# Second edge layer woven between outer products, masks of the message passes doubled in PSUM

## The edit

`group` is no longer a step of its own. Behind every second outer product (t = 1, 3, 5, 7) TensorE issues four matmuls of the second edge layer for the previous pair of steps, so that its 32 matmuls are spread over two steps; the last pair's are issued at the end of the pass by a new function, `last_group`. `fold` and `store` come four steps late in place of three and stand first in a step, and the copy of the layer's sums comes two steps late. `ps_pj` has one PSUM bank in place of two. The other bank holds `mask_ps`: in the message passes VectorE writes each step's mask a second time, there, and the spreads read their mask operand from it in place of SBUF. The mask in SBUF is still built, for the row sums.

```diff
--- before.py
+++ after.py
@@ -575,12 +575,13 @@
     GT = 16 * TC
     with phase(nc, "idx_a", "idx_b", "idx_c", "idx_d", "gath_a", "gath_b", "gath_c", "gath_d",
                "eh_a", "eh_b", "eh_c", "eh_d", "st_a", "st_b", "st_c", "st_d", "masked", "made", "summed",
-               "g_done", "g_sb", "s_sb", "grouped", "pj_sb", "folded", "out_sb", "held_sp", "held_pool") as (
+               "g_done", "g_sb", "s_sb", "grouped", "pj_sb", "folded", "out_sb", "held_sp", "held_pool", "twinned") as (
             block, *sems):
         idx_in, gathered, eh_in, stored = sems[0:4], sems[4:8], sems[8:12], sems[12:16]
         masked, made, summed, g_done, g_sb, s_sb, grouped, pj_sb, folded, out_sb, held_sp, held_pool = sems[16:28]
-
-        def skewed(eng, *steps):
+        twinned = sems[28]
+
+        def skewed(eng, *steps, tail=None):
 
             for i in peeled(eng, BODIES, ahead=2):
                 for h in range(L):
@@ -589,6 +590,8 @@
                             f(i, i * L + h - lag, h - lag)
                         elif not is_first(i):
                             f(i - 1, i * L + h - lag, h - lag + L)
+            if tail is not None:
+                tail()
             for late in range(max(lag for _, lag in steps)):
                 for f, lag in steps:
                     if lag > late:
@@ -652,7 +655,10 @@
                         V.tensor_tensor(m.mask[h], m.mask[h], meta(n, weight).unsqueeze(2).broadcast_to([P, TC, WN]),
                                         ALU.mult).then_inc(masked, 1)
                     if edge_matrices:
-                        dve.wait_ge(masked, n + 1)
+                        V.tensor_tensor(m.mask_ps[h], meta(n, 0).unsqueeze(2).broadcast_to([P, TC, WN]),
+                                        m.node1[:, :].unsqueeze(1).broadcast_to([P, TC, WN]),
+                                        ALU.is_equal).then_inc(twinned, 1)
+                        dve.wait_ge(twinned, n + 1)
                         dve.wait_ge(gathered[h], i * GT + GT)
 
                         for q in range(2):
@@ -663,7 +669,7 @@
                                 m.spread[q],
                                 m.xs[h].rearrange("s (t i) -> s t i", i=D)[:, tiles, :].unsqueeze(3)
                                 .broadcast_to([P, TS, D, WN]),
-                                m.mask[h][:, tiles, :].unsqueeze(2).broadcast_to([P, TS, D, WN]),
+                                m.mask_ps[h][:, tiles, :].unsqueeze(2).broadcast_to([P, TS, D, WN]),
                                 ALU.mult).then_inc(made, 1)
 
         @block.tensor
@@ -688,6 +694,14 @@
                            m.mask[h][:, t, :], start=True, stop=True)
                 s.then_inc(summed, 1)
 
+            def group(matmuls, pair):
+
+                for x in matmuls:
+                    d, j = x // 4, x % 4
+                    last = mm(m.ps_pj[D * j:D * (j + 1), :], m.en2[:, x, :], m.g[pair][:, x, :, :],
+                              start=(d == 0), stop=(d == D // 4 - 1))
+                return last
+
             def outer(i, n, h):
 
                 pe.wait_ge(eh_in[h], i * 16 + 16)
@@ -698,20 +712,22 @@
                     pe.wait_ge(g_sb, n * TC + t + 1)
                     mm(m.ps_g[:, t % 4, :], m.eh[h][:, t * K:(t + 1) * K], m.spread[t // TS][:, t % TS, :, :],
                        start=True, stop=True).then_inc(g_done, 1)
-
-            def group(i, n, h):
-                if h % 2 == 0:
-                    return
-
-                pe.wait_ge(g_sb, n * TC + TC + 4)
-
-                pe.wait_ge(pj_sb, n)
-                out = m.ps_pj[h // 2]
-                for d in range(D // 4):
-                    for j in range(4):
-                        last = mm(out[D * j:D * (j + 1), :], m.en2[:, 4 * d + j, :],
-                                  m.g[h // 2][:, 4 * d + j, :, :], start=(d == 0), stop=(d == D // 4 - 1))
-                last.then_inc(grouped, 2)
+                    if is_first(i) and h < 2:
+                        continue
+
+                    if t == 1 and h % 2 == 0:
+                        pe.wait_ge(g_sb, n * TC + 4)
+                        pe.wait_ge(pj_sb, n + 2)
+                    if t % 2 == 1:
+                        first = (h % 2) * D // 2 + 2 * (t - 1)
+                        last = group(range(first, first + 4), 1 - h // 2)
+                    if t == TC - 1 and h % 2 == 1:
+                        last.then_inc(grouped, 2)
+
+            def last_group():
+                pe.wait_ge(g_sb, BODIES * L * TC + 4)
+                pe.wait_ge(pj_sb, BODIES * L + 2)
+                group(range(D), 1).then_inc(grouped, 2)
 
             def fold(i, n, h):
 
@@ -730,7 +746,7 @@
                 mm(m.ps_out, m.s[h], after, start=True, stop=True).then_inc(folded, 1)
 
             if edge_matrices:
-                skewed(pe, (sum_rows, 0), (outer, 0), (group, 1), (fold, 3))
+                skewed(pe, (fold, 4), (sum_rows, 0), (outer, 0), tail=last_group)
             else:
                 for i in peeled(pe, BODIES):
                     for h in range(L):
@@ -768,7 +784,7 @@
                 act.wait_ge(grouped, n + 5)
 
                 act.wait_ge(folded, n - 3 + L)
-                nc.scalar.activation(m.pj[h // 2], m.ps_pj[h // 2], copy).then_inc(pj_sb, 2)
+                nc.scalar.activation(m.pj[h // 2], m.ps_pj, copy).then_inc(pj_sb, 2)
 
             def store(i, n, h):
                 act.wait_ge(folded, n + 1 + L)
@@ -779,7 +795,7 @@
                 act.dma_start(m.part_dram[bass.ds(n * TC * WN, TC * WN), :], m.part[h]).then_inc(stored[h], 16)
 
             if edge_matrices:
-                skewed(act, (copy_sums, 0), (copy_outer, 0), (copy_groups, 1), (store, 3))
+                skewed(act, (store, 4), (copy_sums, 0), (copy_outer, 0), (copy_groups, 2))
             else:
                 for i in peeled(act, BODIES):
                     for h in range(L):
@@ -1163,7 +1179,8 @@
         m.ps_s = banks_s[:, 0, 0:2 * WN]
         m.ps_out = banks_s[:, 1, 0:D]
         m.ps_s2 = [banks_s[:, h, :] for h in range(2)]
-        m.ps_pj = [banks_p[:, h, 0:2 * TC * WN] for h in range(2)]
+        m.ps_pj = banks_p[:, 0, 0:2 * TC * WN]
+        m.mask_ps = [banks_p[:, 1, h * TC * WN:(h + 1) * TC * WN].rearrange("p (t n) -> p t n", n=WN) for h in range(L)]
         m.ps_p2 = [banks_p[0:NQ, h, :] for h in range(2)]
         m.ps_count = banks_s[0:HI, 0, 0:LO]
         m.ps_src = banks_s[0:NQ, 1, 0:NM]
```

## The computation

```python
eh = relu(e_feat @ en1_w.T + en1_b)              # [E, 128], once
w_e = (eh @ en2_w.T + en2_b).reshape(-1, D, D)   # D = 32
for _ in range(6):
    msg = einsum('ei,eio->eo', out[src], w_e)
    agg = segment_sum(msg, dst, n_nodes) + conv_bias
    m = relu(agg)
    h = gru_cell(m, h, ...)
    out = h
```

## Where the time went without the edit

| | |
|---|---|
| median of 3 | 36752.78 us (36748.92 to 36769.46) |
| the profiled execution's own time | 36735.9 us |
| its span | 36734.1 us |
| PE busy | 19938.3 us (54%) |
| DVE busy | 10182.0 us (28%) |
| ACT busy | 10383.0 us (28%) |
| POOL busy | 26127.1 us (71%) |
| L610, the gathers, POOL | x21824, 24140.6 us busy, 1106 ns mean, idle before 9744.1 us, of it issue 6625.1 |
| L699, the outer products, PE | x23808 records, 11816.6 us |
| L662, the spreads, DVE | x2976, 6698.1 us, 2292 ns mean |
| L712, the second edge layer, PE | x47616 records, 2723.5 us |
| mean granted TensorE clock | 0.755 |

### Its profile

The page is one execution under the profiler, slowest core; times in us unless marked ns, Lnnn a source line. Parts: engine busy times, 40 slices in busy tenths (PEclk is TensorE's granted clock), DMA queues, the critical chain, the costliest instruction groups (busy, mean ns, idle before and its releaser), DMA issues. The chain is left out here.

```text
span 36734.1 us, 465905 instructions
## 1 busy us (share of the span) xinstructions
PE 19938.3 (54%) x139128; PEld 10200.8 (28%) x139128; DVE 10182.0 (28%) x14422; ACT 10383.0 (28%) x27640; POOL 26127.1 (71%) x23430
## 2 busy tenths in 40 slices
PE   5557111111113888788788878878887888111011
PEld 3324000000001443344344334434443443001000
DVE  7655000000001333333333333333333333000000
ACT  0004000000001444344344434434443444000000
POOL 6870775775775887688688768868886886676775
PEclk8779555555556999899899989989998998555555
DMA  2115114114114224222422332242224225014014
GB/s 62 23 24 185 15 15 17 15 15 17 15 15 31 55 55 52 50 54 55 48 55 55 53 50 55 55 47 55 55 54 48 55 55 50 15 15 17 15 15 17
DMA packets 2058079, 1520.36 MB, mean 41 GB/s; under 512 B 1419487, under 2 KB 1801927, under 8 KB 2054464
## 3 DMA queue, kind: packets, MB, share of 16 engines
q0 software_dynamic: 749568, 390.42, 16.1%
q1 hardware_dynamic: 878380, 953.21, 8.7%
q10 hardware_dynamic: 430032, 175.29, 1.8%
HBM read 1250.48 MB, written 253.52 MB: 41 GB/s over the span
## 5 line engine op out<-in xcount | busy, mean ns | idle before, releaser
L610 POOL DMA_INDIRECT sb_xs<-node_rows,sb_idx x21824 | 24140.6, 1106 | 9744.1 <-issue 6625.1
L699 PE MATMUL banks<-sb_spread,sb_eh_sb 128*128 128x512 f32 x23808 | 11816.6, 654 | 2035.5 <-DVE sb_spread L662 1956.7
L662 DVE TENSOR_TENSOR sb_spread<-sb_xs,sb_mask 128x2048 f32<-128x2048 f32 x2976 | 6698.1, 2292 | 11682.8 <-DMA sb_xs<-node_rows,sb_idx 11077.9
L762 ACT ACTIVATE sb_g<-banks 128x512 f32<-128x512 f32 x11904 | 7067.4, 597 | 5626.4 <-PE banks L699 5595.4
L687 PE MATMUL banks_s<-sb_mask,sb_xs 128*32 128x16 f32 x43648 | 998.4, 203 | 11735.7 <-DMA sb_xs<-node_rows,sb_idx 11732.9
L699 PEld LDWEIGHTS banks<-sb_spread,sb_eh_sb 128*128 128x128 f32 x23808 | 4853.8, 209 | 7888.4 <-issue 7292.2
L756 ACT ACTIVATE sb_s<-banks_s 32x32 f32<-32x32 f32 x10912 | 2048.4, 188 | 13026.8 <-PE banks_s L687 12492.8
L647 DVE TENSOR_TENSOR sb_mask<-sb_meta_t,sb_node 128x128 f32<-128x128 f32 x2728 | 785.4, 288 | 11948.4 <-PE banks_s L687 11858.6
L687 PEld LDWEIGHTS banks_s<-sb_mask,sb_xs 128*32 128x32 f32 x43648 | 728.7, 129 | 12014.3 <-issue 11371.4
L712 PE MATMUL banks_p<-sb_g,sb_en 128*32 128x256 f32 x47616 | 2723.5, 381 | 1.9 <-ACT sb_g L762 1.9
L271 POOL DMA_INDIRECT slots<-sb_rows,sb_slot_u x1600 | 1985.8, 1241 | 699.0 <-issue 693.5
(11 more groups left out here) (182 smaller groups left out, 8520.8 us busy)
## 6 DMA issues: line engine op xcount, KB each, us to landing
sb_eh_sb<-eh SPq DMA_DIRECT2D x1488, 512.0 KB
sb_xs<-node_rows,sb_idx POOLq DMA_INDIRECT x21824, 2.3
eh<-sb_eh_sb ACTq DMA_DIRECT2D x248, 512.0 KB, 3.2
sb_idx<-sb_src_t SPq DMA_DIRECT2D x2728, 4.0 KB, 1.7
parts<-sb_part ACTq DMA_DIRECT2D x2728, 16.0 KB, 1.4
sb_g<-parts SPq DMA_DIRECT2D x44, 992.0 KB
slots<-sb_zeros SPq DMA_DIRECT2D x16, 2294.0 KB, 45.8
sb_rowin<-slots SPq DMA_DIRECT2D x248, 148.0 KB, 3.3
```

The costliest lines, as they stand in the source:

```text
L610: nc.gpsimd.indirect_dma_start(m.xs[h][:, t * D:(t + 1) * D], None, m.node_dram, bass.IndirectOffsetOnAxis(ap=m.idx[h][:, t:t + 1], axis=0 ...
L662: V.tensor_tensor(m.spread[q], m.xs[h].rearrange("s (t i) -> s t i", i=D)[:, tiles, :].unsqueeze(3) .broadcast_to([P, TS, D, WN]), m.mask[ ...
L699: mm(m.ps_g[:, t % 4, :], m.eh[h][:, t * K:(t + 1) * K], m.spread[t // TS][:, t % TS, :, :], start=True, stop=True).then_inc(g_done, 1)
L762: nc.scalar.activation(m.g[h // 2][:, :, (h % 2) * TC + t, :], m.ps_g[:, t % 4, :].rearrange("k (i n) -> k i n", n=WN), copy).then_inc(g_s ...
```

## A guess before measuring

GpSimd's gathers were taken to bound the kernel, TensorE close behind: 10.0 us a step plus 0.25 for weaving, 2.05 us less than 12.3, over 1,488 steps 3,050 us less. Predicted 33,700 us, range 33,300 to 34,700.

## Timing with the edit

The kernel now needs 4.8% less time.

The kernel takes 34971.97 us (median of 8, 34967.4 to 34975.86) against 36748.34 us before, a ratio of 0.9516 (95% interval 0.9506 to 0.9526). It is 1,776 us faster; the forecast was 3,050 us faster, and the time lies above the range of 33,300 to 34,700. The profiled execution's span is 34987.1 us.

What follows compares the result with a forecast made beforehand.

Steps and rivals of the forecast that it cites:

- gathers set the pace and are slowed by a spread with two SBUF operands: Message passes: GpSimd's eight gathers make a step 12.3 us; two meeting spreads take 2.68 and 1.90 us, not 1.24.
- the second mask hides on VectorE: Message passes: building the extra mask, some 0.3 us of VectorE, adds no time, VectorE being busy 155 of 400 us.
- TensorE needs some 9.7 us a step at full clock: Message passes: TensorE, 10.5 us a step at clock 0.92, would need about 9.7 at full clock; weaving removes no matmul.
- the allowance for weaving: Message passes: 0 to 1 us a step, likeliest 0.25, for changes between 128-wide and 32-wide weights and lower-clock stretches.
- the gathers' 10.0 us: Message passes: with the mask operand in PSUM, eight undisturbed gathers at 1.25 us make a step, 2.3 us less.
- the gain holds in all 1,488 steps: Message passes: the saving per step was multiplied by 1,488 steps, giving 3,050 us in all.
- the forecast 2.05 us: Message passes: likeliest saving per step, from 12.3 us to 10.25 us.

## Afterwards

### Why the prediction was wrong

The words first. A gather is an indirect DMA that GpSimd issues, eight to a step; a spread is the VectorE instruction that multiplies gathered rows by the mask; the weave is the placing of four small matmuls of the second edge layer (128x32 weights) behind every second large one, the outer product (128x128 weights).

The main cause of the 1,776 us is the mask operand's move to PSUM. It freed GpSimd's gathers: under a spread they take 0.94 us in place of 1.9 to 3.1, their mean fell from 1106 to 946 ns, and with the mask's move alone the kernel took 33,649.81 us, 0.9196 of its time (on a second chip, as all experiments, where the kernel before took 36,600.09). The weave is worth 0.3% by itself: with the mask back in SBUF the kernel took 36,488.49 us (ratio 0.9972). On top of the mask's move it takes gain away: a step is 11.1 us with both, and 9.97 us with the mask moved and no weave.

- **That gathers set the pace and are slowed by a spread with two SBUF operands** was right. Before the change 260 gathers with a gap of 0.30 us before each fill a window of 400 us, 12.3 us a step, and with only the mask moved 321 fill it again at 1.25 us each. The Trainium skill, "SBUF — State Buffer", section "Who interferes with whom", has the rule for two SBUF inputs against a GpSimd instruction that reads SBUF; the traces agree in the spread's part of it, 2.01 and 1.90 us with two such inputs and 0.94 with one. That it is a read of the gather's that waits, no run shows.
- **That the second mask hides on VectorE** was right: it is 0.29 us, and VectorE is busy 180 of 400 us.
- **That TensorE needs some 9.7 us a step at full clock, without the weave's cost** was near: with the mask moved and no weave it is busy 384.62 us in 40.1 steps, 9.6 us a step, and the clock is 1.00. No run needed the weave for that.
- **The step that failed is the allowance for weaving: 0 to 1 us a step, likeliest 0.25.** The forecast put it on top of the gathers' 10.0 us and came to 10.25; measured are 11.1 us, so in its own terms the allowance was 1.1 us. That is also more than its upper end, and 1 us a step in all 1,488 steps would already have given some 34,800 us, above the range's 34,700. The way of adding was wrong too. The weave's cost falls on TensorE, not on the gathers, and the longer of the two sets the step: 0.25 us on TensorE's own time would have hidden under the gathers' 10.0. TensorE's own time is 4 x 2.16 + 0.81 = 9.46 us (two outer products and four small matmuls four times, without a cost of changing, and the small work between steps), and the weave added 1.6 us to it: it then needs 11.04 us a step. Of this 1.27 us are four ways from 128-wide to 32-wide weights and back, 0.32 us each. With the small matmuls woven in eights, two such ways a step in place of four, the kernel took 34,129.92 us, its timeline has 0.30 us for one way, and its step is 0.7 us shorter. The Trainium skill, "TensorEngine Tiling (Array Packing)", section "Key Properties", says that changing the tiling mode drains TensorE; the trace agrees in that the weight load at a change isn't hidden, and the cost is 0.32 us. The other 0.31 us were not in the sum at all: the last woven group ends right before `fold` (the matmul that adds the layer's partial sums), which then waits 0.63 us every second step for ScalarE's copy of these sums. The page has 459.8 us of this wait in the kernel after; before the change, and with the mask moved and no weave, there is none, as a step's outer products lie between that copy and `fold`. So a step takes 11.1 us, not 10.25; 0.85 us over 1,320 steps are 1,120 us.
- **That the gain holds in all 1,488 steps** was wrong too. The edges fill 1,760 of a pass's 1,984 tiles (counted from the inputs), so the last 28 of its 248 steps are empty, 168 in the six passes, and 1,320 are not. The windows view shows this stretch at 300 us of the kernel before, 250 us of the one after, and 300 us with the mask moved and no weave:

```profile
14425.00:14725.00 300.00, 232.01 (x1475) 111.50 (x1473) 98.66 (x63) 126.71 (x291) 217.26 (x177) 0.88 0.93 46
```

```profile
14200.00:14450.00 250.00, 215.15 (x1252) 78.84 (x1250) 87.24 (x73) 107.11 (x246) 137.10 (x146) 0.91 0.92 51
```

```profile
13925.00:14225.00 300.00, 232.20 (x1476) 111.59 (x1474) 102.93 (x84) 126.84 (x292) 157.94 (x167) 0.88 0.92 48
```

The columns are time, busy time and count of PE, PEld, DVE, ACT and POOL, then clock, DMA share and GB/s. By the gathers (177, 146 and 167) a step takes 13.6, 13.7 and 14.4 us in the three kernels, with a DMA share of 0.92 to 0.93, against 0.22 to 0.28 in a steady stretch. Neither part of the change made these steps shorter. 168 steps that gain nothing, at the forecast 2.05 us, are 340 us of the shortfall.

Sum for the kernel after: 1,320 steps at 12.3 - 11.1 = 1.2 us are 1,580 us of the measured 1,776; the remaining 190 us weren't taken apart. The forecast time was 1,270 us too low, which is 1,120 and 340 less those 190.

### To carry to other kernels

Before weaving small matmuls between large ones, look whether the two use the same weight width: four 32-wide matmuls are 0.45 us of work here, and each time they cut into a run of 128-wide ones they cost 0.32 us more. One long run cost nothing here (9.97 us a step without the weave, at the gathers' own rate), where another engine sets the pace and the buffers even out long and short steps. When a cost falls on an engine that does not set the pace, add it to that engine's own time and take the longer of the two, and do not add it to the pace. A step's cost read in a steady stretch has to be multiplied by the number of steps that look like it; one window at a pass's end would have shown that a ninth of them do not.

### What the runs showed of the hardware

- One operand's place decides whether GpSimd's indirect gathers are held up beside the spread, a VectorE instruction of 2.29 us either way: 0.94 us a gather with the mask in PSUM, 1.9 to 3.1 us with it in SBUF. The hold lasts to the end of the VectorE instruction: in the kernel before, a pair of spreads from 24018.56 us of 4.49 us, taken as two equal ones, has them end at 24020.81 and 24023.05, and the two gathers that start under them end at 24021.67 and 24023.87, 0.86 and 0.82 us later. All 34 slowed gathers in two stretches of 100 us (from 13,000 and 24,000 us) end 0.81 to 0.90 us after the end of a spread.
- In the empty tiles at a pass's end the gathers' packets are far dearer. The DMA view of the kernel before, its software queue in 200 us of a steady stretch, and then in 200 us of the empty one, the last 40 of them behind the pass's gathers (packets, MB, share of 16 engines):

```profile
q0 software_dynamic: 4096, 2.11, 6.8%
```

```profile
q0 software_dynamic: 3072, 1.58, 68.6%
```

That is 0.053 us of one engine a packet (0.068 x 16 x 200 / 4096) against 0.71 us. The slots of empty tiles are zero-filled, so all their indices name the same row; that the same row is what makes the packets dear is read from the code and was not tried.
- The clock rose from 0.92 in a steady stretch to 1.00 when TensorE's gaps of about 2 us before a step's outer products closed, with the weave or without it (388 and 385 of 400 us busy, 341 before). With the weave and the mask in SBUF gaps of 0.4 to 2.2 us are still there, and the clock is 0.98, at 369 us busy. What the lower level costs is seen in the kernel before: from 25,699 to 25,798 us the eight outer products of a step take 7.13 us five times and 8.56, 9.93 and 10.14 us three times, each of these three behind a gap of 2.0 to 2.1 us; other gaps of 1.3 to 2.2 us were followed by 7.13.
